# Order of two transposing DMAs on SyncE's queue in the last four turns of a windowed-attention layer

## The edit

From turn 28 on SyncE issues the transpose of `x1`, and with it the load of the next rows, ahead of the transpose of `attn` of the same turn; until turn 27 the order stays. Behind the last turn the store of tile 28 (`N4`) moves between the transposes of `x1` of tiles 29 and 30. No other engine's program changes, and no wait is added or removed.

```diff
             for s in range(1, NT):
                 p, r1, r = s - 1, s - 3, s - 4
-                attn_t(p)
+                if s < Q_END:
+                    attn_t(p)
                 if s == 1:
                     sp.dma_start(beta_b, ap(beta_d, 0, [[0, 128], [1, D]])).then_inc(d_beta, 16)
                 if r1 >= 0:
                     x1_t(r1)
                 if s + 1 < NT:
                     load_r(s + 1)
+                if s >= Q_END:
+                    attn_t(p)
                 if r >= 0:
                     store(r)
             x1_t(N3)
+            store(N4)
             x1_t(N2)
-            for r in (N4, N3, N2):
+            for r in (N3, N2):
                 store(r)
```

## The computation

```python
# x: 16 sequences x 2048 rows x 1024, float32
def attention(x, Wq, bq, Wk, bk, Wv, bv, Wo, bo):
    # 16 query heads, 2 key/value heads, head size 64, each row looks at a window of 256 rows
    q, k, v = x @ Wq + bq, x @ Wk + bk, x @ Wv + bv
    scores = einsum(q, windows(k))
    return (softmax(scores) @ windows(v)) @ Wo + bo

def ffn(x):
    # W_real, W_imag: 512 x 512, unfolded from the G factors
    out_real = x_real @ W_real.T - x_imag @ W_imag.T + bias_real
    out_imag = x_real @ W_imag.T + x_imag @ W_real.T + bias_imag
    return concatenate([out_real, out_imag])

x = layernorm(x + attention(x))
x = layernorm(x + ffn(x))
```

## The kernel as it stood

| | |
|---|---|
| time, median of 3 | 533.82 us (533.55 to 533.89) |
| the profiled execution's own time | 533.67 us |
| its span, slowest core | 532.1 us (cores 527.3 to 532.1) |
| TensorE busy | 487.6 us (92%) |
| VectorE busy | 372.3 us (70%) |
| ScalarE busy | 283.5 us (53%) |
| GpSimd busy | 168.9 us (32%) |
| mean granted TensorE clock | 0.978 (cores 0.974 to 0.988) |

### Profiler output for the unedited kernel

One profiled execution on the slowest core, in us unless ns is written; L12 is line 12 of the kernel. 1 busy time (PEld: TensorE's weight loads), 2 busy tenths in 40 slices (PEclk: granted clock), 3 DMA queues, 4 the chain that ended last, 5 costly groups with the idle time before them and its releaser, 6 DMA issues.

```text
span 532.1 us, 11293 instructions; the slowest of 8 cores (527.3 to 532.1 us)
## 1 busy us (share of the span) xinstructions
PE 487.6 (92%) x3920; PEld 227.2 (43%) x3920; DVE 372.3 (70%) x611; ACT 283.5 (53%) x332; POOL 168.9 (32%) x118
## 2 busy tenths in 40 slices
PE   0789899999999999999999999999999999788795
PEld 0534444444444444444444444444444444233342
DVE  4304577678867777678867777678867779566676
ACT  0447665565555555465555555565555566355433
POOL 8000244233233332232233332232233333223521
PEclk9999899999999999999999999999999999788899
DMA  7999965554555556555565556565554442444613
GB/s 100 148 170 180 232 123 134 105 128 121 125 140 97 125 137 139 105 129 117 128 140 95 126 137 140 101 131 116 112 119 95 104 121 52 108 119 118 101 58 121
DMA packets 82807, 65.15 MB, mean 122 GB/s; under 512 B 67776, under 2 KB 68288, under 8 KB 82752
## 3 DMA queue, kind: packets, MB, share of 16 engines
q1 hardware_dynamic: 75984, 51.17, 40.1%
q0 software_dynamic: 6768, 13.26, 17.4%
HBM read 44.63 MB, written 16.78 MB: 115 GB/s over the span
## 4 chain that ended last, share of the span: by engine, by line
PE 49%; DVE 24%; issue 13%; DMA 8%; POOL 2%; DVEq 1%; SPq 1%; ACT 1%; ACTq 0%; POOLq 0%
PE pW L441 15%; PE pW L390 13%; DVE st L718 7%; PE pW L455 6%; PE pW L421 6%; DVE xb L713 5%; PE pS L400 5%; DMA XT<-xt 5%; DVE xr L713 5%; DVE attn L703 3%; DMA x1T<-x 3%; PE pW L375 2%; DVE EX L690 1%; DVE xb L773 1%; DVE VB L682 1%
## 5 line engine op out<-in xcount | busy, mean ns | idle before, releaser
L575 ACT ACTIVATE EX<-pS,shift 128x2048 bf16<-128x2048 f32 x96 | 188.7, 1966 | 123.5 <-PE pS L400 123.5
L338 POOL TENSOR_TENSOR xb<-x,beta_b 128x1024 f32<-128x1024 bf16 x32 | 68.2, 2133 | 218.0 <-DVE x L767 202.9
L390 PE MATMUL pW<-XT,wq_sb 128*128 128x512 bf16 x512 | 121.4, 383 | 1.4 <-DMA XT<-xt 1.4
L455 PE MATMUL pW<-wo_sb,attnT 128*128 128x512 bf16 x496 | 116.3, 380 | 0.0
L346 POOL TENSOR_TENSOR xr<-xr,bo_b 128x1024 f32<-128x1024 f32 x32 | 75.4, 2357 | 108.7 <-DVE EX L690 87.4
L690 DVE TENSOR_TENSOR EX<-EX,mask_s 128x2048 bf16<-128x2048 bf16 x64 | 81.5, 1274 | 22.3 <-ACT EX L575 22.3
L713 DVE TENSOR_TENSOR xb<-pW,xb 128x512 f32<-128x512 f32 x62 | 42.7, 688 | 74.2 <-PE pW L441 74.2
L562 ACT ACTIVATE QT<-pW,bq_sb 128x512 bf16<-128x512 f32 x64 | 44.0, 688 | 66.3 <-PE pW L390 64.6
L441 PE MATMUL pW<-wrt,x1T 128*128 128x512 bf16 x248 | 66.1, 390 | 12.8 <-DMA x1T<-x 12.8
L455 PEld LDWEIGHTS pW<-wo_sb,attnT 128*128 128x128 bf16 x496 | 45.3, 98 | 59.9 <-issue 12.7
L390 PEld LDWEIGHTS pW<-XT,wq_sb 128*128 128x128 bf16 x512 | 46.5, 98 | 51.5 <-issue 5.5
(11 more groups left out here) (65 smaller groups left out, 278.1 us busy)
## 6 DMA issues: line engine op xcount, KB each, us to landing
xr<-x SPq DMA_DIRECT2D x32, 512.0 KB, 4.9
y<-xb SPq DMA_DIRECT2D x31, 512.0 KB, 5.1
XT<-xt POOLq DMA_DIRECT2D x32, 256.0 KB, 5.0
wq_sb<-wq POOLq DMA_DIRECT2D x8, 256.0 KB, 21.5
wo_sb<-wo POOLq DMA_DIRECT2D x4, 512.0 KB, 35.0
bo_b<-bo SPq DMA_DIRECT2D x1, 512.0 KB, 9.0
beta_b<-beta SPq DMA_DIRECT2D x1, 512.0 KB, 6.2
y<-xb SPq DMA_DIRECT2D x2, 256.0 KB, 2.2
```

Source lines behind the costliest of these rows:

```text
L338: gp.tensor_tensor(xb[:, r1 % 4 * D:(r1 % 4 + 1) * D], x1[:, r1 % 2 * D:(r1 % 2 + 1) * D], beta_b, ALU.add).then_inc(gp_b, 1)
L390: i = pe.matmul(p, wq_sb[:, t * 1024 + c * 128:t * 1024 + (c + 1) * 128], rhs_x(g, c), start=c == 0, stop=c == 7)
L455: i = pe.matmul(ps, attnT[:, p % 2 * D + c * 128:p % 2 * D + (c + 1) * 128], wo_sb[:, half * 4096 + c * 512:half * 4096 + (c + 1) * 512], ...
L575: act.activation(EX[:, e0:e0 + 2048], pS, AF.Exp, bias=shift).then_inc(act_e, 1)
```

## A guess before measuring

In the last four turns the kernel was taken as bound by TensorE, and TensorE by a late-issued transfer. 533.8 - 12.8 (waits) - 5 (slow matmuls) + 3 (VectorE) = 519 us, range 515.5 to 525.

## Measured

Faster: a run takes 3.1% less time than it did.

| | before | after |
|---|---|---|
| time, median | 533.86 us (533.55 to 535.18) | 518.09 us (516.3 to 518.45) |
| ratio | | 0.9693, 95% interval 0.9666 to 0.9721 |
| span of the slowest core | 532.1 us | 516.5 us |
| spans of the cores | 527.3 to 532.1 us | 511.6 to 516.5 us |
| mean granted TensorE clock | 0.974 to 0.988 | 0.993 to 0.998 |

The change makes the kernel 15.8 us faster. TensorE's busy time on the slowest core falls by 6.9 us although it runs the same matmuls.

A forecast was written before the change was run, and what follows sets the result against it.

The forecast's parts named there:

- The main cause: Last four turns: TensorE waits for x1T, issued late by SyncE behind attention's transpose; all four waits, 12.8 us, should go.
- Slow matmuls behind the waits: FFN matmuls on TensorE after the four gaps: slow time, 0.8 us each for the first four; 5 us should go.
- VectorE gives some back: Last four turns: VectorE lets a 14.5 us turn shrink to some 11.3 us, not TensorE's 10.3; 3 us given back.
- The way to a slower kernel: 512 KB row load and store delay attentionT some 5 us in each of four turns; near 537 us; slower 0.03.
- The tail: Behind the last scores: shifted, not changed; the store moved ahead of the last x1 transpose costs at most 0.4 us.

## Review

### Why the prediction was right

The forecast was 519 us, with the range 515.5 to 525; measured were 518.09 us, from 533.86.

**The main cause: a ready transfer waited behind one that was not.** The prediction said that TensorE waits for a transposed tile, x1T, which SyncE issues late. The runs show it. From turn 28 on VectorE completes attention behind the FFN's residuals, 5.3 us later than x1 of the same turn in turn 28 and 8.5 to 10.3 us later in turns 29 to 31. SyncE's program asked for attention first, and its wait held up the x1 transpose: in turn 30 its input was ready at 472.1 us and it was issued at 482.18. TensorE therefore waited four times for x1T, 4.13, 2.38, 2.55 and 3.73 us, 12.8 us in sum. Three of these waits in the trace before, core 1:

```profile
455.47 1.87 PE L441 MATMUL pW<-wrt,x1T 128*128 128x512 bf16 x4 [4.13 <-DMA x1T<-x]
...
471.05 1.49 PE L441 MATMUL pW<-wrt,x1T 128*128 128x512 bf16 x4 [2.38 <-DMA x1T<-x]
...
501.35 1.08 PE L441 MATMUL pW<-wrt,x1T 128*128 128x512 bf16 x4 [3.73 <-DMA x1T<-x]
```

After the change the transpose is issued within 0.13 us of the end of its input and none of these waits is left. With the x1 transpose alone moved, the kernel took 516.93 us and had the whole gain (ratio 0.9692 against 0.9693). With it moved in turn 31 alone, it took 528.5 us against 533.77: one wait gone, three left. The Trainium skill, in "DMA: Bandwidth & Descriptors", section "Anatomy of one DMA — SWDGE (gpsimd) path", states that DMA engines do not wait on semaphores, and that any wait is done on the issuing sequencer before dispatch. The trace of SyncE's queue agrees by the 10 us above.

**Slow matmuls behind the waits: right in kind, too small in size.** The prediction put 5 us on them. From the landing of x1T to the end of the FFN (with one block of scores between its halves) TensorE took 6.8, 5.7 and 5.5 us in turns 29 to 31, against 4.1 us in turn 28, and 5.1 against 3.5 us in the tail: 7.3 us together. The prediction's own figures, 0.8 us for the first four matmuls behind each wait and about as much behind them, make some 6.5 us over four waits; it wrote 5 without saying why. The rest is that in turn 29 the slow stretch did not end with the eight matmuls of the first half: it ran through the four matmuls of scores, 1.03 us where they take 0.60, and into the next four, 1.65 us where they take 1.04, at a mean granted clock of 0.58 from 455.47 us to the end of the FFN:

```profile
458.98 1.03 PE L400 MATMUL pS<-QT,KT 64*128 64x512 bf16 x4
459.94 1.65 PE L441 MATMUL pW<-wit,x1T 128*128 128x512 bf16 x4
```

The kernel with the old order and matmuls that fill the waits measured the same term by itself: 7.2 us (533.77 to 526.53; by the interval of the ratio 5.4 to 8.5), with the granted clock at 1.00 where its mean had been 0.79 to 0.89, between the two levels of 1.2 and 2.4 GHz. So about two fifths of the time that went from turn 28 on (7.3 of 17.6 us) is clock, and it shows as 6.9 us less busy time of TensorE. The 7.3 us are those of the slowest core; by the same count the other cores lost between some 2.5 us (core 0) and 8.7 us (core 2).

**VectorE gives some back: right.** The prediction let the turns shrink to 11.3 us, because VectorE's work fills them, and not to TensorE's 10.3, and gave back 3 us. Turns 29 and 30 became 10.9 and 11.2 us, and TensorE has new waits of 0.56, 0.84 and 0.84 us for ScalarE's exponential and 0.48 us for VectorE, 2.7 us in all. ScalarE is only the messenger: its exponential comes late because the row statistics ahead of it in its program wait for VectorE. With 7/8 of one mask multiplication left out, 0.9 us less of VectorE per turn, the turns took 10.3 us, these waits were gone, and the kernel took 513.88 us. This is TensorE's view of the waits for the exponential in turns 29 to 31, after:

```profile
455.08 0.61 PE L404 MATMUL pS<-QT,KT 64*128 64x512 bf16 x4 [0.56 <-ACT EX L579]
...
466.29 0.61 PE L404 MATMUL pS<-QT,KT 64*128 64x512 bf16 x4 [0.84 <-ACT EX L579]
...
477.51 0.61 PE L404 MATMUL pS<-QT,KT 64*128 64x512 bf16 x4 [0.84 <-ACT EX L579]
```

and this is ScalarE in turn 30, where the statistics (ln) wait for VectorE's mv and the next turn's first exponential stands behind them:

```profile
473.10 0.30 ACT L584 ACTIVATE ln<-mv,eps 128x1 f32<-128x1 f32 x1 [1.02 <-DVE mv L725]
...
474.27 1.25 ACT L609 ACTIVATE xb<-xb,nb,rs 128x1024 f32<-128x1024 f32 x1
475.42 1.95 ACT L579 ACTIVATE EX<-pS,shift 128x2048 bf16<-128x2048 f32 x1
```

The account closes: 12.8 us of waits, 7.3 us of slow matmuls, less 2.7 us of new waits, make 17.4 us; the stretch from turn 28 to the transposes on TensorE became 17.6 us shorter. Of the profiled cores, the one after had reached turn 28 1.5 us later, which the change doesn't touch, and the tail took 0.5 us more, which gives the 15.6 us between the two spans. That the forecast of 519 came within 1 us is in part luck: 2.3 us too little for the clock and 2 us of late start and longer tail that were not foreseen nearly cancelled.

**The way to a slower kernel did not come.** The strongest rival was that the 512 KB load and store, now around the attention transpose, would delay the transposed attention by 5 us a turn. It landed 3.1 to 4.5 us after issue (3.2 to 5.1 before), and TensorE never waited for it.

**The tail: nearly as forecast.** It was taken as shifted, not changed, and took 26.2 us against 25.6. The earlier store of tile 28 is not needed for the gain, since the kernel with the x1 transpose alone moved, 516.93 us, had the same ratio without it.

### What to carry to other kernels

A queue issued by one engine is a program with waits: list for each transfer when its input is ready and when its output is wanted, and put the one that is ready first in front, above all where the producer's order changes late in the kernel (here from turn 28 on). Price a short wait of TensorE with the slow matmuls behind it, measured from landing to the end of the group that follows, and on every core; here 12.8 us of waits carried 7.3 us of them on the slowest core, and similar waits 2.5 to 8.7 us on the others. Then look for the engine that bounds the shortened turn, as it keeps part of the gain: here VectorE, 0.6 to 0.9 us a turn.

### What the runs showed of the hardware that was not expected

The same instruction of VectorE took longer beside GpSimd's. The second mask multiplication (128x2048 bf16) took 1.59 us in all four last turns after the change and 1.22 us in turns 29 to 31 before; in turn 28 before, where it also overlapped GpSimd's addition by 0.5 us, it took 1.59 us too. In the trace after, core 3, VectorE and GpSimd in turn 29:

```profile
457.64 2.14 POOL L342 TENSOR_TENSOR xb<-x,beta_b 128x1024 f32<-128x1024 bf16 x1 [5.49 <-DVE x L771]
...
459.28 1.59 DVE L694 TENSOR_TENSOR EX<-EX,mask_s 128x2048 bf16<-128x2048 bf16 x1
```

and before, core 1, turn 30, where GpSimd had ended at 474.5:

```profile
472.38 2.13 POOL L338 TENSOR_TENSOR xb<-x,beta_b 128x1024 f32<-128x1024 bf16 x1 [5.50 <-DVE x L767]
...
477.65 1.22 DVE L690 TENSOR_TENSOR EX<-EX,mask_s 128x2048 bf16<-128x2048 bf16 x1
```

Where it is slow, it starts 0.5 us before GpSimd's addition ends, and it takes 0.37 us more. The last x1 normalization likewise took 1.43 us where it overlaps GpSimd's addition by 0.9 us, 1.12 us in the same place before, where it overlaps it by 0.6 us, and 0.81 us elsewhere. The 0.3 us between the two are a little over half of the longer tail. After, core 3:

```profile
499.61 2.14 POOL L342 TENSOR_TENSOR xb<-x,beta_b 128x1024 f32<-128x1024 bf16 x1 [4.13 <-ACT x L604]
...
500.87 1.43 DVE L771 TENSOR_SCALAR x<-xr,mv,rs 128x1024 bf16<-128x1024 f32 x1 [0.28 <-ACT rs L586]
```

The Trainium skill, in "SBUF — State Buffer", section "Who interferes with whom", states that a VectorE instruction with two SBUF inputs contends with a GpSimd instruction that reads SBUF, because its second input comes through a read interface that the two share. The overlaps of the mask multiplication, which has two such inputs, agree with that in kind. The sentence doesn't cover the normalization, which reads one full tile. No run here took GpSimd's work away, so the cause is argued and not shown.

The slow matmuls also vary by core for similar waits. Behind its last wait, of 3.30 us, core 0 ran its FFN matmuls at full speed; core 1, behind 3.73 us, took 1.91 us for the four that follow the first four. The mean granted clock from the landing to the end of the FFN was 1.00 on core 0 and 0.67 on core 1. A wait of this length doesn't always lower the clock, and the longer wait isn't always the dearer one: on core 2 a last wait of 2.77 us was followed by 0.67 as well. Nor was the slowest core the one with the lowest clock: core 2 had a mean of 0.974 and took 531.7 us, core 1 had 0.978 and 532.1 us. What decides it stays open. The two profiles before, core 0 (start us, us, instruction, then the columns as in the windows above):

```profile
498.37 0.81 PE L441 MATMUL pW<-wrt,x1T 128*128 128x512 bf16 x3 [3.30 <-DMA x1T<-x]
499.01 1.03 PE L441 MATMUL pW<-witn,x1T 128*128 128x512 bf16 x4
...
498.15:501.60 3.45, 3.23 (x15) 1.56 (x17) 1.35 (x2) 0.07 (x1) 3.18 (x2) 1.00 0.52 119
```

and core 1:

```profile
502.22 1.91 PE L441 MATMUL pW<-witn,x1T 128*128 128x512 bf16 x4
...
501.35:506.48 5.13, 5.13 (x16) 1.99 (x17) 1.39 (x2) 0.00 (x0) 4.06 (x2) 0.67 0.39 82
```
